# DLRM tower with a compressed interaction network: x replicated in PSUM, sums over d moved, a third GpSimd unit in slot 5, replicas of slots 7 and 8 by transfer and ScalarE

### What does this kernel compute?

```python
e = stack([tbl_f[ids[:, f]] for f in range(32)], axis=1)     # (1024, 32, 16), float32
x0 = xk = e
for W in (W0, W1, W2):                                       # (32, 32, 64), (32, 64, 64), (32, 64, 64)
    xk = relu(einsum('bmd,bhd,mhk->bkd', x0, xk, W))         # (1024, 64, 16)
    outs.append(sum(xk, axis=2))
z = concatenate(outs, axis=1)                                # (1024, 192)
h = concatenate([z, dense_ctx], axis=1)
h = relu(h @ W_top1 + b_top1)                                # 512
h = relu(h @ W_top2 + b_top2)                                # 256
y = h @ W_top3
```

### What does the change do?

It does four things. ScalarE copies `x_rep` of chunks 2, 3 and 4 into the PSUM bank `misc` (`X_AT`: at the head of slots 2, 4 and 5), and VectorE's products of layer 0 read it there; the matmuls that keep TensorE busy write another bank. The sums over d are given to slots 2, 7, 8 and 9, none to slot 6. GpSimd makes three units of slot 5 and VectorE one less (`POOL_TILES`). The replicas of slots 7 and 8 no longer come from TensorE: SyncE's queue and ScalarE's load `state` with a broadcast into SBUF, and ScalarE copies both halves to PSUM.

```diff
--- before.py
+++ after.py
@@ -45,11 +45,15 @@
 GATHERS_BEHIND = {8: (0, 1), 12: (0, 2), 16: (1, 1), 20: (1, 2), 24: (2, 1), 28: (2, 2)}
 
 
-REP_AFTER = {0: 3, 1: 0, 2: 0, 3: 1, 5: 3, 6: 2, 7: 1, 8: 1}
+REP_AFTER = {0: 3, 1: 0, 2: 0, 3: 1, 5: 3, 8: 1}
+
+REP_BY_DMA = (7, 8)
 REP_AT_START = {5}
-POOL_TILES = {5: 4, 6: 6, 7: 6, 8: 6, 9: 6}
+POOL_TILES = {5: 6, 6: 6, 7: 6, 8: 6, 9: 6}
 POOL_FROM = 5
 L0_AT = {3: (0, 2), 5: (0, 3), 6: (0, 4)}
+
+X_AT = {2: 2, 4: 3, 5: 4}
 
 LOADS = [("store", 0, 0), ("w2", 0, 0), ("m", 0, 0), ("m", 0, 1), ("store", 1, 0), ("m", 0, 2), ("m", 0, 3), ("m", 1, 0), ("m", 1, 1)]
 for _c in range(BY_SQUARES, NC):
@@ -84,6 +88,11 @@
 def unit_tiles(i):
 
     return 2 if i == 0 else UNIT // cols(i)
+
+
+def pe_reps(i):
+
+    return sum(j not in REP_BY_DMA for j in range(i + 1))
 
 
 def pool_units(i):
@@ -101,9 +110,8 @@
     return max(NUMBER[(i, v, u)] for v, u in slot_units(i))
 
 
-SUMS = {i: [SLOTS[i - 1]] for i in range(POOL_FROM + 1, NS)}
-for _n, _s in enumerate([(0, c) for c in range(NC - 1)] + SLOTS[:3] + [(0, NC - 1)] + SLOTS[3:POOL_FROM]):
-    SUMS[POOL_FROM + 1 + _n // 4].append(_s)
+
+SUMS = {2: [(0, 0), (0, 1), (1, 0)], 7: [(0, 2), (1, 1), (0, 3), (1, 2)], 8: [(0, 4), (1, 3), (1, 4), (2, 0), (2, 1)], 9: [(2, 2), (2, 3)]}
 
 
 WA, WB, WD = 0, ST * K, 2 * ST * K
@@ -145,6 +153,7 @@
         w_sb = [None, sb("w1_sb", [128, 2, T, K]), sb("w2_sb", [128, 2, T, K])]
         state = [[sb(f"state{l}_{c}", [128, HALF[c]]) for c in range(NC)] for l in range(3)]
         rep_sb = [sb(f"rep_sb{i}", [128, cols(i)]) if pooled(i) else None for i in range(NS)]
+        rep0_sb = {i: sb(f"rep0_sb{i}", [128, cols(i)]) for i in REP_BY_DMA}
         prod = sb("prod", [128, RING, UNIT])
         prod_pool = sb("prod_pool", [128, POOL_RING, UNIT])
         prod0 = sb("layer0_prod", [128, PRODUCTS * MAXC])
@@ -181,6 +190,7 @@
         h1_ps = [rep[0][:, n, 0:2 * BCORE].rearrange("p (f b) -> p f b", b=BCORE) for n in range(2)]
         h2_ps = [rep[1][:, f, 0:BCORE] for f in range(F2 // 128)]
         y_ps = misc[0:1, 0:BCORE]
+        x_ps = misc[:, 0:MAXC]
 
         ids_in = sem("ids_in")
         early_in = [sem(f"early_in{n}") for n in range(2)]
@@ -202,6 +212,7 @@
         xsq_ready = sem("xsq_ready")
         sums_ready = sem("sums_ready")
         sums_squared = sem("sums_squared")
+        x_in_psum = sem("x_in_psum")
         l0_done = sem("l0_done")
         l0_begun = sem("l0_begun")
         l0_products = sem("l0_products")
@@ -209,6 +220,8 @@
         state_ready = [sem(f"state_ready{l}") for l in range(3)]
         rep_by_pe = sem("rep_by_pe")
         rep_copied = sem("rep_copied")
+        rep_in = {i: [sem(f"rep_in{i}_{v}") for v in range(2)] for i in REP_BY_DMA}
+        rep_in_psum = sem("rep_in_psum")
         unit_ready = sem("unit_ready")
         unit_used = sem("unit_used")
         pool_ready = sem("pool_ready")
@@ -255,7 +268,20 @@
 
         def copied(eng, i):
 
-            eng.wait_ge(rep_copied, i - POOL_FROM + 1)
+            if i in REP_BY_DMA:
+                eng.wait_ge(rep_in[i][1], 2 * 16)
+            else:
+                eng.wait_ge(rep_copied, pe_reps(i) - pe_reps(POOL_FROM) + 1)
+
+        def load_rep(eng, i, v):
+
+            l, c = SLOTS[i][0] - 1, SLOTS[i][1]
+            eng.wait_ge(state_ready[l], c + 1)
+            for a in range(2):
+                at = K * a + M * v
+                src = state[l][c][at:at + M, None, :].to_broadcast([M, Q, HALF[c]])
+                dst = (rep_sb if v else rep0_sb)[i][:, HALF[c] * a:HALF[c] * a + HALF[c]]
+                eng.dma_start(dst, src).then_inc(rep_in[i][v], 16)
 
         block = ctx.enter_context(nc.Block())
 
@@ -303,6 +329,8 @@
             for src, dst in ((wt1, wt1_sb[:, :, :]), (wt1d, wt1d_sb[:, :]), (wt2, wt2_sb[:, :, :]), (bt2, bt2_sb[:, :]),
                              (wt3, wt3_sb[:, :]), (dense, dense_sb[:, :])):
                 sp.dma_start(dst, src).then_inc(top_in, 16)
+            for i in REP_BY_DMA:
+                load_rep(sp, i, 0)
             sp.wait_ge(y_taken, 1)
             sp.dma_start(out, y_sb).then_inc(out_done, 16)
             sp.wait_ge(out_done, 16)
@@ -384,11 +412,11 @@
                     dve.wait_ge(l0_used, c - BY_SQUARES)
                 t1 = m_pieces(c)[0][1]
                 dst = prod0[:, 0:PRODUCTS * COLS[c]].rearrange("p (t c) -> p t c", t=PRODUCTS)
-                dve.wait_ge(xrep_in[c], 16)
+                dve.wait_ge(x_in_psum, c - BY_SQUARES + 1)
                 m_loaded(dve, c, t1)
-                multiply(dst[:, 0:t1, :], m_rep[c][:, 0:t1, :], x_rep[c][:, :]).then_inc(l0_begun, 1)
+                multiply(dst[:, 0:t1, :], m_rep[c][:, 0:t1, :], x_ps).then_inc(l0_begun, 1)
                 m_loaded(dve, c, PRODUCTS)
-                multiply(dst[:, t1:PRODUCTS, :], m_rep[c][:, t1:PRODUCTS, :], x_rep[c][:, :]).then_inc(l0_products, 1)
+                multiply(dst[:, t1:PRODUCTS, :], m_rep[c][:, t1:PRODUCTS, :], x_ps).then_inc(l0_products, 1)
 
             for i, (l, c) in enumerate(SLOTS):
                 count = unit_tiles(i)
@@ -400,8 +428,10 @@
                                                 wother_sb[:, :, :], ALU.add).then_inc(w0_ready, 1)
                     if i in L0_AT and L0_AT[i][0] == n:
                         layer0_products(L0_AT[i][1])
-                    if n == 0:
-                        dve.wait_ge(rep_by_pe, i + 1)
+                    if n == 0 and i in REP_BY_DMA:
+                        dve.wait_ge(rep_in_psum, 2 * (i - REP_BY_DMA[0]) + 2)
+                    elif n == 0:
+                        dve.wait_ge(rep_by_pe, pe_reps(i))
                         if pooled(i):
                             copied(dve, i)
                     number = NUMBER[(i, v, u)]
@@ -471,12 +501,29 @@
                 l, c = SLOTS[i]
                 relu(l, c, acc[i % 2])
 
+            def x_to_psum(c):
+
+                if c > BY_SQUARES:
+
+                    act.wait_ge(l0_products, c - BY_SQUARES)
+                act.wait_ge(xrep_in[c], 16)
+                nc.scalar.copy(x_ps, x_rep[c][:, :]).then_inc(x_in_psum, 1)
+
             def copy_rep(i):
 
                 if pooled(i):
-                    act.wait_ge(rep_by_pe, i + 1)
+                    act.wait_ge(rep_by_pe, pe_reps(i))
                     dst = rep_sb[i][:, :].rearrange("p (a c) -> p a c", a=2)
                     nc.scalar.copy(dst, rep_at(i, 1)).then_inc(rep_copied, 1)
+
+            def rep_to_psum(i):
+
+
+                act.wait_ge(unit_ready, last_unit(i - 2) + 1)
+                for v in range(2):
+                    act.wait_ge(rep_in[i][v], 2 * 16)
+                    src = (rep_sb if v else rep0_sb)[i][:, :].rearrange("p (a c) -> p a c", a=2)
+                    nc.scalar.copy(rep_at(i, v), src).then_inc(rep_in_psum, 1)
 
             def spread_z(l, dst):
 
@@ -489,6 +536,8 @@
                 square_x(c)
                 relu0(c)
             for i in range(NS):
+                if i in X_AT:
+                    x_to_psum(X_AT[i])
                 if i in REP_AT_START:
                     copy_rep(i)
                 l0_first = i in L0_AT and L0_AT[i][0] <= REP_AFTER.get(i, NS)
@@ -498,7 +547,13 @@
                     copy_rep(i + 1)
                 if i in L0_AT and not l0_first:
                     relu0(L0_AT[i][1])
+                if i + 1 == REP_BY_DMA[0]:
+                    load_rep(act, i + 1, 1)
+                if i + 1 in REP_BY_DMA:
+                    rep_to_psum(i + 1)
                 relu_slot(i)
+                if i + 2 in REP_BY_DMA[1:]:
+                    load_rep(act, i + 2, 1)
                 if i == NS - 2:
 
                     spread_z(0, z01_sb)
@@ -547,15 +602,13 @@
             def layer0_by_products(c):
 
                 h = HALF[c]
-                if c == BY_SQUARES:
-                    keep_clock(misc, 1)
                 pe.wait_ge(w0_ready, 1)
                 pe.wait_ge(state_ready[0], c)
+                if c == BY_SQUARES:
+                    keep_clock(acc0, 1)
                 pe.wait_ge(l0_begun, c - BY_SQUARES + 1)
                 for t in range(PRODUCTS):
                     if t == m_pieces(c)[0][1]:
-                        if c == BY_SQUARES:
-                            keep_clock(misc, 1)
                         pe.wait_ge(l0_products, c - BY_SQUARES + 1)
                     for a in range(2):
                         at = COLS[c] * t + h * a
```

### What did one profiled run look like?

How to read it: one execution, slowest core, us unless ns; L and a number is a source line. 1 busy time by engine, 2 the same in 40 slices (tenths; PEclk the granted TensorE clock), 3 DMA queues, 4 the chain that set the end, 5 groups by cost and what they waited for, 6 DMA issues and landing times. The chain is left out here.

```text
span 117.6 us, 2274 instructions; the slowest of 8 cores (110.3 to 117.6 us)
## 1 busy us (share of the span) xinstructions
PE 104.7 (89%) x928; PEld 70.2 (60%) x928; DVE 78.4 (67%) x94; ACT 15.2 (13%) x39; POOL 66.5 (57%) x50
## 2 busy tenths in 40 slices
PE   4996399987695898998998999899999999999993
PEld 4971366765484763784444646455666666666790
DVE  2040102904999747969998999999999995990211
ACT  0400251610000000100003102110111011010212
POOL 0076743727466475736600964996697896992000
PEclk9999859999999999999999999999999999999999
DMA  2991165169126993348951698065000000000000
GB/s 41 224 306 35 15 198 179 26 144 376 40 53 103 183 396 142 50 9 214 418 190 45 159 276 361 12 149 219 4 3 6 0 0 0 0 17 0 0 0 3
DMA packets 6800, 13.51 MB, mean 115 GB/s; under 512 B 2147, under 2 KB 3701, under 8 KB 6790
## 3 DMA queue, kind: packets, MB, share of 16 engines
q1 hardware_dynamic: 4886, 11.34, 29.2%
q10 hardware_dynamic: 880, 1.77, 5.3%
q0 software_dynamic: 1024, 0.26, 5.0%
HBM read 12.81 MB, written 0.52 MB: 113 GB/s over the span
## 5 line engine op out<-in xcount | busy, mean ns | idle before, releaser
L415 DVE TENSOR_TENSOR prod<-m_rep,rep 128x1024 f32<-128x1024 f32 (+1 forms) x54 | 58.0, 1134 | 7.9 <-DMA m_rep<-x_scratch 4.3
L585 PE MATMUL slot_acc<-prod,w_sb 128*64 128x256 f32 (+1 forms) x528 | 52.6, 333 | 4.8 <-issue 3.3
L321 POOL DMA_INDIRECT gath<-in_tables,rows_sb x32 | 31.6, 988 | 26.3 <-ACT state L460 12.7
L585 PEld LDWEIGHTS slot_acc<-prod,w_sb 128*64 128x64 f32 x528 | 32.6, 136 | 21.5 <-issue 8.7
L335 POOL TENSOR_TENSOR prod_pool<-m_rep,rep_sb 128x1024 f32<-128x1024 f32 x14 | 34.7, 2506 | 13.6 <-ACT rep_sb L479 11.4
L585 PE MATMUL slot_acc<-prod_pool,w_sb 128*64 128x256 f32 x112 | 14.5, 380 | 0.0
L378 DVE TENSOR_TENSOR layer_prod<-m_rep,x_rep 128x1024 f32<-128x1024 f32 (+1 forms) x6 | 10.9, 1847 | 3.4 <-DMA m_rep<-x_scratch 3.4
L460 ACT ACTIVATE state<-slot_acc 128x256 f32<-128x256 f32 (+1 forms) x10 | 3.4, 341 | 55.3 <-PE slot_acc L585 42.7
L585 PEld LDWEIGHTS slot_acc<-prod_pool,w_sb 128*64 128x64 f32 x112 | 8.0, 137 | 4.2 <-issue 0.3
L575 PE MATMUL rep<-state,early_sb 64*128 64x256 f32 (+1 forms) x80 | 9.7, 360 | 0.5 <-ACT state L460 0.5
L244 DVE COPY x_blocks<-gath 32x64 f32<-32x64 f32 x6 | 1.2, 195 | 11.1 <-DMA gath<-in_tables,rows_sb 11.0
(11 more groups left out here) (46 smaller groups left out, 41.9 us busy)
## 6 DMA issues: line engine op xcount, KB each, us to landing
m_rep<-x_scratch SPq DMA_DIRECT2D x6, 768.0 KB, 8.3
m_rep<-x_scratch SPq DMA_DIRECT2D x5, 512.0 KB, 6.9
m_rep<-x_scratch SPq DMA_DIRECT2D x4, 256.0 KB, 4.4
wt_sb<-in_wt SPq DMA_DIRECT2D x2, 512.0 KB
x_rep<-x_scratch SPq DMA_DIRECT2D x3, 256.0 KB, 4.9
early_sb<-in_early ACTq DMA_DIRECT2D x1, 544.0 KB, 5.4
w_sb<-in_w ACTq DMA_DIRECT2D x1, 512.0 KB
gath<-in_tables,rows_sb POOLq DMA_INDIRECT x32
```

Of the source, the lines that this page charges most:

```text
L321: pool.indirect_dma_start(out=gath[c][:, g, :], out_offset=None, in_=tables, in_offset=bass.IndirectOffsetOnAxis(ap=rows_sb[:, n:n + 1], a ...
L415: nc.vector.tensor_tensor(dst, src, state_rep, ALU.mult).then_inc(unit_ready, 1)
L585: last = nc.tensor.matmul(acc[i % 2][K * a:K * a + K, 0:h], w_sb[l][:, v, t0 + k, :], src[:, at:at + h], start=start and k == 0, stop=stop ...
```

### How long did it take before?

| | before |
|---|---|
| median of 3 runs | 120.16 us |
| the profiled execution | 119.42 us, span 117.6 us (core 4) |
| spans of cores 0 to 3 | 114.3, 110.3, 113.7, 111.1 us |
| spans of cores 4 to 7 | 117.6, 116.3, 116.4, 116.2 us |
| TensorE matmul busy | 104.7 us (89%) |
| VectorE busy | 78.4 us (67%) |
| GpSimd busy | 66.5 us (57%) |
| ScalarE busy | 15.2 us (13%) |

### What was expected?

VectorE and the transfers bound 53 to 76 us, TensorE the rest behind it. Of 4.6 us saved without new waits, slot 5's late replica (about 4.5 us) leaves about 1.2 us at the end: 119.0 us, range 115.8 to 121.8.

### Did it help?

New time over old: 1.060, so slower.

With the change the kernel takes 127.53 us (median of 4 runs, 126.75 to 129.36). The ratio to before is 1.060, with a 95% interval of 1.049 to 1.070: the change made the kernel 6% slower. The forecast was 119.0 us, within 115.8 to 121.8. Some executions of each kernel are slower, with a lower granted clock on one die, so ratios and intervals compare the fast ones alone, while medians are of all (three of the six in experiment 3 took 125.3 to 126.3 us).

A forecast was written before the change was run, and what follows sets the result against it.

The forecast's parts named there:

- The wait ahead of slot 5: Head of slot 5: ScalarE's copy of x delays the replica from 64.7 to 69.3 us; VectorE and GpSimd lose about 4.5 us.
- What the wait costs: Slots 5 and 6: slot 5's units end at 75.0 us, and TensorE still ends slot 6 at 86.6, as before (86.5).
- Just in time: Slot 7: its replica by transfer, behind the top weights in SyncE's queue, lands near 84 us, as it is needed.
- The gain without the new waits: Whole kernel: were there no new wait, TensorE would save 4.6 us.
- the 2.1 us for the replications: TensorE, slots 7 and 8: two replications at 1.07 us each are removed, about 2.1 us.
- The gains on VectorE: Slot 5 and layer 0: one unit (1.15 us) goes to GpSimd, and the slow product becomes 2.2 us shorter.
- The product of layer 0: VectorE, layer 0: the 3.9 us product that reads x in SBUF while GpSimd works becomes 2.2 us shorter.
- GpSimd's third unit in slot 5: Slot 5: one VectorE unit (1.15 us) goes to GpSimd, idle there from 69.5 to 72.3 us, so it is free.
- VectorE's sums ahead of slots 7 and 8: VectorE, ahead of slots 7 and 8: 3.2 us of sums move or stay under TensorE's slack.

The follow-up runs named there:

- experiment 3: The change with chunk 4's x copied behind slot 5's replica and the replicas of slots 7 and 8 from TensorE again; ratio to before 0.978.

### Why was the prediction wrong?

The main cause of the 6% is the place of one copy. ScalarE executes in order, and the copy of chunk 4's x to PSUM stood in front of the copy of slot 5's replica, for which VectorE and GpSimd both wait; the x landed at 68.5 us and the replica had been ready near 63.6. With that copy moved behind the replica's, and nothing else, the kernel took 1.013 times the time before and not 1.060. The second cause is the late replica of slot 7: with the replications of slots 7 and 8 given back to TensorE, and nothing else, it took 1.030.

- **The wait ahead of slot 5 was foreseen and rightly sized.** The prediction had x land near 68.1 us and the replica copied at 69.3; in the trace ScalarE began with x at 68.50 and VectorE with slot 5 at 69.69. A transfer's landing time and the order of one engine's instructions, both in the profile before, were enough.
- **What the wait costs was the step that failed.** The prediction followed VectorE's products from the late replica, and had TensorE end slot 6 at 86.6 us, as before the change. It ended near 91.0, 4.4 us later. Two terms were missing. The first is TensorE's own work. It began slot 5 at 70.96. Slot 5 is eight groups of 0.87 us and a replication of 1.07, together 8.0 us; layer 0's chunk 4 is 2.2 us and slot 6 eight groups, 6.9 us. So it could end slot 6 at 88.1 at the best, and VectorE's pace in slot 5's first group adds some 0.7 us (3.35 us for what takes 2.6). TensorE's groups follow each other without a gap there, so it has nothing to catch up with. The second is the clock, for which the sum had no term. TensorE stood idle for 5.0 us, the granted clock fell to 0.50, and the first 24 matmuls took 5.39 us. With filling matmuls in the hole the clock stayed at 1.00, they took 3.35, and slot 5's stretch of TensorE's timeline was 16.3 us instead of 18.2. So this term was nothing in the prediction and measured 1.9 us. Together these make 90.7 of the 91.0 us. The Trainium skill (TensorE: Matmul & The Clock Gate, "Why this matters for your kernels") warns of idle gaps between bursts of matmuls; the trace agrees for this hole, with 0.50 behind 5.0 us and 1.00 where the gap was filled.
- **"Just in time" for slot 7's replica was wrong.** The prediction saw that the transfer lies behind the top weights in SyncE's queue, and had it land near 84 us. It was issued from 85.16 on, as slot 5 had ended late, and copied to PSUM at 91.50, over 6 us later. TensorE waited 2.97 us, and the clock fell to 0.50 again: from slot 7's first matmul to the replication for slot 9 it took 10.2 us, and 9.2 on core 0 of the same execution, whose clock had not fallen there. ScalarE's half, which has no weights in front of it in its own queue, was little faster (84.59 to 90.42, when GpSimd began: 5.8 us). With x moved and the weights behind the replicas the wait on TensorE was 0.56 us, against 3.39 with x moved alone. The Trainium skill (DMA: Bandwidth & Descriptors, "Issuing engines are not separate DMA queues") says that transfers of different issuing engines run on the same 16 transfer engines; the traces agree, as these were busy for 0.89 of the time between 84 and 88 us, and ScalarE's half took 4.7 us instead of 5.8 once the weights on SyncE's queue came later. Putting TensorE's replications back instead brought the time from 1.060 to 1.030 of that before.
- **The gain without the new waits was put too high.** 4.6 us were said to be free; the terms named for it (2.1, 1.15 and 2.2 us) add up to 5.5, and the prediction doesn't say what it took off. With x moved and TensorE's replications put back the kernel was 2.2% faster than before (2.6 us of 120), which is what the forecast of 4.6 leaves without the 2.1 us for the replications. With x moved and the two replications left to the transfers, weights last, it was 1.5% faster. The intervals of the two overlap (0.968 to 0.988 and 0.979 to 0.992), so the two replications, 2.1 us in the sum, returned nothing that the time shows. In the trace, part of them turned into a wait for the slower way round (state to SBUF to PSUM takes 4.5 us and two copies of 0.59 even with the weights last; TensorE's takes 1.1), part into groups that VectorE paces, and 1.2 us went with a slow small copy at the end (below).
- **The gains on VectorE were right in kind and size.** The product of layer 0 that took 3.92 us took 1.75 once x was in PSUM, with GpSimd busy beside it both times. GpSimd's third unit in slot 5 fitted into idle time: it ended at 71.8 us and the next began at 72.9, in the kernel with x moved and TensorE's replications back. The Trainium skill (SBUF — State Buffer, "SBUF: two separate sides") says that a VectorE operation with two SBUF inputs and a GpSimd operation that reads SBUF lock each other out; the trace agrees, with 3.92 against 1.75 us. One reading was off without weight in the sum: VectorE's sums ahead of slots 7 and 8 are 2.8 us in the trace before (1.45 and 1.31), and not 3.2.

What stays open: the time that the clock costs in the whole kernel. The trace shows 1.9 us in slot 5's stretch, but with the holes filled the kernel took 1.052 (1.034 to 1.069) against 1.060 (1.049 to 1.070), which the intervals don't separate.

### What carries over to other kernels?

When a copy is moved to an idle engine, read in the trace when its input lands and what stands behind it in that engine's order: an engine that is 13% busy can still hold up all the others. Price a hole on the bounding engine as the hole, plus what the lower clock costs behind it, and don't count on the engine to catch up later: here all its work from the hole on, 8.0 us in slot 5 alone, had still to be done. A transfer that replaces work of the bounding engine needs its own timetable, with what else the transfer engines carry in those microseconds.

### What did the runs show of the hardware?

- The clock doesn't fall by the length of a wait alone. In the change TensorE's granted clock was 0.50 from 94 to 96 us, behind 2.97 us of idling. With x copied behind the replica it was 1.00 from 84 to 88 us, in the middle of which 3.39 us of idling ended:

```profile
84.00:88.00 4.00, 1.16 (x10) 0.70 (x12) 2.53 (x3) 1.42 (x3) 4.00 (x3) 1.00 0.23 37
```

  Within one execution of the change, 2.36 us of idling brought it to 0.50 on core 0, and 2.48 us on core 2 left it at 1.00.
- A tiny copy on VectorE goes with 1.2 us at the end. `z_sb<-z_half`, 64x64 from SBUF to SBUF, took 0.90 us in the change and 2.27 us with x moved, and both times it ended within 0.1 us of GpSimd's unit beside it. The timeline of VectorE and GpSimd with x moved:

```profile
99.22 7.01 POOL L363 TENSOR_TENSOR prod_pool<-m_rep,rep_sb 128x1024 f32<-128x1024 f32 x3 [1.08 <-issue]
99.33 2.35 DVE L445 TENSOR_TENSOR prod<-m_rep,rep 128x1024 f32<-128x1024 f32 x2
101.70 2.27 DVE L402 COPY z_sb<-z_half 64x64 f32<-64x64 f32 x1
```

  GpSimd's three units take some 2.34 us each, so the second runs from 101.6 to 103.9, and the copy, which comes 0.1 us after its start, ends at 103.97. On the slowest cores of the three kernels in which it took 1.9 us or more the last stretch was 22.4 us, and 21.1 or 21.2 in the others. The eight cores of the change split the same way: 0.90 to 0.97 us and a last stretch of 21.2 on the three cores whose clock had fallen behind slot 7's wait, 2.27 to 2.29 us and 22.4 to 22.5 on the other five. So where the copy starts against GpSimd's units blurs comparisons of these kernels by 1%. That the copy makes the 1.2 us fits every row, but no run moved it alone.
